# Values product of an attention kernel: from split operands to plain 4-byte floats, two key chunks in the two column halves of TensorE's array

**Profile.** How to read it: one execution, slowest core, us unless ns; L and a number is a source line. 1 busy time by engine, 2 the same in 40 slices (tenths; PEclk the granted TensorE clock), 3 DMA queues, 4 the chain that set the end, 5 groups by cost and what they waited for, 6 DMA issues and landing times. The chain is left out here.

```text
span 2284.2 us, 47615 instructions
## 1 busy us (share of the span) xinstructions
PE 2190.3 (96%) x12892; PEld 1840.5 (81%) x12892; DVE 1886.0 (83%) x3692; ACT 1599.2 (70%) x2831; POOL 1789.0 (78%) x1809
## 2 busy tenths in 40 slices
PE   3899999999999999999999999999999999995998
PEld 2688888888888888888888888888888888874787
DVE  5688888888888888888888888888888888876997
ACT  2577777777777777777777777777777777763665
POOL 2788888888888888888888888888888888754786
PEclk8899999999999999999999999999999999996999
DMA  4233333333333333333333233333333333201110
GB/s 152 86 98 110 109 91 98 110 98 87 97 110 100 105 110 97 110 101 93 104 108 93 85 106 110 95 110 104 102 110 96 92 110 105 80 19 55 39 46 29
DMA packets 126213, 214.79 MB, mean 94 GB/s; under 512 B 17218, under 2 KB 42562, under 8 KB 125924
## 3 DMA queue, kind: packets, MB, share of 16 engines
q1 hardware_dynamic: 126132, 214.25, 32.0%
q0 software_dynamic: 48, 0.13, 0.1%
HBM read 116.80 MB, written 30.41 MB: 64 GB/s over the span
## 5 line engine op out<-in xcount | busy, mean ns | idle before, releaser
L763 DVE TENSOR_TENSOR pt_lo<-t_ps,pt_hi 128x512 fp32r<-128x512 f32 x1024 | 695.1, 683 | 138.8 <-ACT pt_hi L703 123.6
L540 POOL TENSOR_SCALAR probs<-probs,rinv 128x1024 f32<-128x1024 f32 x512 | 576.6, 1126 | 209.5 <-DVE rinv L805 209.4
L703 ACT ACTIVATE pt_hi<-t_ps 128x512 fp32r<-128x512 f32 x1024 | 607.4, 597 | 96.3 <-PE t_ps L598 91.8
L727 ACT ACTIVATE probs<-s_ps,low 128x1024 f32<-128x1024 f32 x512 | 570.5, 1114 | 94.1 <-PE t_ps L598 94.0
L598 PE MATMUL t_ps<-ident,probs 128*128 128x128 f32 x4096 | 618.8, 274 | 17.9 <-POOL probs L540 14.3
L798 DVE CUSTOM_DVE_ANT_0 s_ps<-s_ps,mask_bias 128x1024 f32<-128x1024 f32 x512 | 626.1, 1223 | 9.6 <-PE s_ps L613 9.4
L598 PEld LDWEIGHTS t_ps<-ident,probs 128*128 128x128 f32 x4096 | 493.7, 141 | 158.2 <-DVE pt_lo L763 32.0
L626 PE MATMUL pv_ps<-pt_hi,v_stack 128*128 128x512 f32 x1024 | 448.3, 438 | 0.1
L627 PE MATMUL pv_ps<-pt_lo,v_stack 128*128 128x512 f32 x1024 | 403.2, 394 | 0.0
L613 PE MATMUL s_ps<-k_stack,q_hi 128*128 128x512 f32 x1024 | 364.5, 437 | 0.0
L613 PE MATMUL s_ps<-k_stack,q_lo 128*128 128x512 f32 x1024 | 322.0, 396 | 0.0
(11 more groups left out here) (145 smaller groups left out, 3999.6 us busy)
## 6 DMA issues: line engine op xcount, KB each, us to landing
raw<-in_ctxT SPq DMA_DIRECT2D x128, 256.0 KB, 3.5
q_hi<-q_pair_hi SPq DMA_DIRECT2D x256, 128.0 KB, 3.2
q_lo<-q_pair_lo SPq DMA_DIRECT2D x256, 128.0 KB, 2.6
raw<-xn_scratch SPq DMA_DIRECT2D x64, 256.0 KB, 3.7
y_sb<-y_scratch SPq DMA_DIRECT2D x32, 512.0 KB, 4.1
y_scratch<-y_sb SPq DMA_DIRECT2D x32, 512.0 KB, 2.7
raw<-in_wq SPq DMA_DIRECT2D x32, 256.0 KB, 2.6
raw<-in_wk SPq DMA_DIRECT2D x32, 256.0 KB, 4.4
```

The lines of the kernel that those rows point to most:

```text
L540: pool.tensor_scalar(tile, tile, rinv[:, t:t + 1], 1.0, ALU.mult, ALU.mult).then_inc(normed, 1)
L703: act.activation(pt_hi[:, c % 4], t_ps[:, r], ACT.Copy).then_inc(t_hi, 1)
L727: act.activation(probs[:, t % (2 * QT)], s_ps[:, t % 2], ACT.Exp, bias=low[:, t:t + 1], scale=-1.0, accum_out=rowsum[:, t:t + 1]).then_inc ...
L763: dve.tensor_tensor(pt_lo[:, c % 4], t_ps[:, r], pt_hi[:, c % 4].bitcast(F32), ALU.subtract).then_inc(t_lo, 1)
```

**Timings so far.**

| what | value |
|---|---|
| time, median of 3 runs | 2281.41 us (2281.07 to 2281.44) |
| span of the profiled execution | 2284.2 us |
| PE (TensorE matmul) busy | 2190.3 us, 96% |
| PEld (TensorE weight load, beside PE) busy | 1840.5 us, 81% |
| DVE busy | 1886.0 us, 83% |
| POOL (GpSimd) busy | 1789.0 us, 78% |
| ACT busy | 1599.2 us, 70% |
| DMA queue of the transfers, share of 16 engines | 32.0% |

**Computes.**

```python
def _L0_xattn_ref(x, context, mask, Wq, Wkv, Wout, b_out):
    HEADS = 16
    DIM_HEAD = 64
    SCALE = DIM_HEAD ** (-0.5)
...
    q = x @ Wq.T
    kv = context @ Wkv.T
    k, v = jnp.split(kv, 2, axis=-1)
...
    sim = jnp.einsum('bhid,bhjd->bhij', q, k) * SCALE
    sim = jnp.where(mask[:, None, None, :], sim, max_neg)
    attn = jax.nn.softmax(sim, axis=-1)
    out = jnp.einsum('bhij,bhjd->bhid', attn, v)
    out = out.transpose(0, 2, 1, 3).reshape(B, Nq, HEADS * DIM_HEAD)
    return out @ Wout.T + b_out
...
x = x + _L0_xattn_ref(_layernorm(x, axis=-1), ctx_1024, mask_BxS2_bf1, L0_xattn_Wq, L0_xattn_Wkv, L0_xattn_Wout, L0_xattn_b_out)
x = x + _L0_ffn_ref(_layernorm(x, axis=-1), ...)
```

**Change tried.** Values and probabilities are no longer split. v_raw is copied once by GpSimd into v_now (float32), and the two transposed chunks of a slot are copied whole from PSUM into pt, the first by ACT, the second by DVE. A chunk's product is one plain float32 matmul with 64 weight columns; the even chunk writes rows 0 to 63 of pv_ps, the odd chunk rows 64 to 127, and the sum of the two is taken where the two partial sums were added before. The semaphores count accordingly: pv once a slot, taken once a chunk for each copying engine.

```diff
--- before.py
+++ after.py
@@ -285,9 +285,9 @@
         q_hi, q_lo = (sb(f"q_{x}", [P, QUAD, NQ], F32R) for x in ("hi", "lo"))
         k_st = sb("k_stack", [P, QUAD, NKV], F32R)
         v_raw = sb("v_raw", [P, KC, QUAD, DH])
-        v_st = sb("v_stack", [P, QUAD, KC, 2, DH], F32R)
+        v_now = sb("v_now", [P, QUAD, KC, DH])
         probs = sb("probs", [P, 2 * QT, NKV])
-        pt_hi, pt_lo = (sb(f"pt_{x}", [P, 4, NQ], F32R) for x in ("hi", "lo"))
+        pt = sb("pt", [P, 4, NQ])
         u_half, u_raw = sb("u_half", [P, NQ]), sb("u_raw", [P, PAIR, NQ])
         u_hi, u_lo = (sb(f"u_{x}", [P, PAIR, NQ], F32R) for x in ("hi", "lo"))
         y_sb = sb("y_sb", [P, QT, D])
@@ -310,14 +310,15 @@
         x_normed, y_added = sem("x_normed"), sem("y_added")
         tile_stored = sem("tile_stored")
         loaded = {j: sem(f"loaded_{j[0]}{j[2]}") for j in LOADS}
-        split = {k: sem(f"split_{k}") for k in PIECES}
+        split = {k: sem(f"split_{k}") for k in PIECES if k != "vs"}
         unit = {k: sem(f"unit_{k}") for k in PER_QUAD}
         unit_hi = {k: sem(f"unit_hi_{k}") for k in "kq"}
         done = {k: sem(f"done_{k}") for k in PER_QUAD}
         k_lo_a = sem("k_lo_a")
         scored, masked, exped = sem("scored"), sem("masked"), sem("exped")
         inverted, normed = sem("inverted"), sem("normed")
-        turned, t_hi, t_lo = sem("turned"), sem("t_hi"), sem("t_lo")
+        turned, taken = sem("turned"), [sem("taken_act"), sem("taken_dve")]
+        v_copied = sem("v_copied")
         pv = sem("pv")
         q_copied = [sem(f"q_copied{m}") for m in range(PAIR)]
         u_half_ready, u_ready = sem("u_half_ready"), sem("u_ready")
@@ -463,7 +464,7 @@
 
             kind, _, m = job
             if kind == "vs":
-                return v_raw[:, :, m], v_st[:, m, :, 0], v_st[:, m, :, 1]
+                return v_raw[:, :, m], v_now[:, m], None
             if kind == "us":
                 return u_raw[:, m], u_hi[:, m], u_lo[:, m]
             src = raw[:, LOADS.index(job) % RAW]
@@ -489,7 +490,7 @@
                 if kind == "vs":
                     if m == 0:
                         wait(pool, done["v"], i, 4, 4 * dn + 4)
-                    wait(pool, pv, i, 32, 32 * (dn - 1) + KC * (m + 1))
+                    wait(pool, pv, i, SLOTS, SLOTS * (dn - 1) + QT * (m + 1))
                     return
                 if kind == "us":
 
@@ -514,8 +515,9 @@
                         if is_first(i):
                             wait(pool, split[kind], i, 2 * PIECES[kind], 2 * (PIECES[kind] * dn + m))
                         stand_alone(pool, passed_pool)
-                        pool.tensor_scalar(hi, src, 1.0, 1.0, ALU.mult, ALU.mult).then_inc(split[kind], 1)
-                    for kind, dn, m in jobs if not is_first(i) else ():
+                        pool.tensor_scalar(hi, src, 1.0, 1.0, ALU.mult, ALU.mult)\
+                            .then_inc(v_copied if kind == "vs" else split[kind], 1)
+                    for kind, dn, m in [j for j in jobs if j[0] != "vs"] if not is_first(i) else ():
                         src, hi, lo = operands((kind, dn, m))
                         wait(pool, split[kind], i, 2 * PIECES[kind], 2 * (PIECES[kind] * dn + m) + 1)
                         pool.tensor_tensor(lo, src, hi.bitcast(F32), ALU.subtract).then_inc(split[kind], 1)
@@ -590,8 +592,7 @@
                 return last
 
             def transpose_chunk(i, dn, g, j, r):
-                c = KC * g + 2 * j + r
-                wait(pe, t_lo, i, 32, 32 * dn + c - 1)
+                wait(pe, taken[r], i, SLOTS, SLOTS * dn + QT * g + j)
                 if j == 0 and r == 0:
                     wait(pe, normed, i, SLOTS, SLOTS * dn + QT * (g + 1))
                 for t in range(QT):
@@ -618,13 +619,13 @@
                 for r in range(2):
                     c = KC * g + 2 * j + r
                     if not turns:
-                        wait(pe, t_lo, i, 32, 32 * dn + c + 1)
+                        wait(pe, taken[r], i, SLOTS, SLOTS * dn + QT * g + j + 1)
                     if j == 0 and r == 0:
                         wait(pe, u_ready, i, 4, 4 * dn + g)
-                        wait(pe, split["vs"], i, 8, 2 * (4 * dn + g + 1))
-                    lhsT = v_st[:, g, 2 * j + r].rearrange("p t d -> p (t d)")
-                    pe.matmul(pv_ps[:], lhsT, pt_hi[:, c % 4], start=c % KC == 0, stop=False)
-                    pe.matmul(pv_ps[:], lhsT, pt_lo[:, c % 4], start=False, stop=c % KC == KC - 1).then_inc(pv, 1)
+                        wait(pe, v_copied, i, QUAD, QUAD * dn + g + 1)
+                    last = pe.matmul(pv_ps[r * DH:(r + 1) * DH], v_now[:, g, 2 * j + r], pt[:, c % 4],
+                                     start=j == 0, stop=j == QT - 1)
+                last.then_inc(pv, 1)
 
             def ready(i, kind, dn, m):
 
@@ -692,21 +693,21 @@
                     act.activation(qp_hi[:], m_ps[:], ACT.Copy, scale=-DH ** -0.5).then_inc(unit_hi["q"], 1)
                 else:
                     if m == 0:
-                        wait(act, split["vs"], i, 8, 8 * dn)
+                        wait(act, v_copied, i, QUAD, QUAD * dn)
                     act.activation(v_raw[:, 2 * m:2 * m + 2].rearrange("p c h d -> p c (h d)"),
                                    m_ps[:].rearrange("p (c n) -> p c n", c=2), ACT.Copy).then_inc(done["v"], 1)
 
-            def chunk_hi(i, dn, g, j, r):
-                c = KC * g + 2 * j + r
+            def take_chunk(i, dn, g, j):
+                c = KC * g + 2 * j
                 wait(act, turned, i, 32, 32 * dn + c + 1)
-                wait(act, pv, i, 32, 32 * dn + c - 3)
-                act.activation(pt_hi[:, c % 4], t_ps[:, r], ACT.Copy).then_inc(t_hi, 1)
+                wait(act, pv, i, SLOTS, SLOTS * dn + QT * g + j - 1)
+                act.activation(pt[:, c % 4], t_ps[:, 0], ACT.Copy).then_inc(taken[0], 1)
 
             def body(i):
                 for s in range(SLOTS):
                     du, gu, ju = at_lag(s, U_LAG)
                     if ju == QT - 1 and valid(i, du):
-                        wait(act, pv, i, 32, 32 * du + KC * (gu + 1))
+                        wait(act, pv, i, SLOTS, SLOTS * du + QT * (gu + 1))
 
 
                         own, other = (slice(0, DH), slice(DH, P)) if gu % 2 == 0 else (slice(DH, P), slice(0, DH))
@@ -717,7 +718,7 @@
                         evacuate(i, *todo)
                     dt, gt, jt = at_lag(s, T_LAG)
                     if valid(i, dt):
-                        chunk_hi(i, dt, gt, jt, 0)
+                        take_chunk(i, dt, gt, jt)
                     de, ge, je = at_lag(s, 1)
                     if valid(i, de):
                         t = QT * ge + je
@@ -726,8 +727,6 @@
                             wait(act, turned, i, 32, 32 * de + KC * (ge - 1))
                         act.activation(probs[:, t % (2 * QT)], s_ps[:, t % 2], ACT.Exp, bias=low[:, t:t + 1],
                                        scale=-1.0, accum_out=rowsum[:, t:t + 1]).then_inc(exped, 1)
-                    if valid(i, dt):
-                        chunk_hi(i, dt, gt, jt, 1)
 
             run_loop(act, body, -1, STEPS)
 
@@ -757,11 +756,11 @@
                     dst = y_sb[:, 2 * m:2 * m + 2].rearrange("p t d -> p (t d)")
                     dve.tensor_tensor(dst, m_ps[:], dst, ALU.add).then_inc(done["o"], 1)
 
-            def chunk_lo(i, dn, g, j, r):
-                c = KC * g + 2 * j + r
-                wait(dve, t_hi, i, 32, 32 * dn + c + 1)
-                dve.tensor_tensor(pt_lo[:, c % 4], t_ps[:, r], pt_hi[:, c % 4].bitcast(F32),
-                                  ALU.subtract).then_inc(t_lo, 1)
+            def take_chunk(i, dn, g, j):
+                c = KC * g + 2 * j + 1
+                wait(dve, turned, i, 32, 32 * dn + c + 1)
+                wait(dve, pv, i, SLOTS, SLOTS * dn + QT * g + j - 1)
+                dve.tensor_copy(pt[:, c % 4], t_ps[:, 1]).then_inc(taken[1], 1)
 
             def body(i):
                 for s in range(SLOTS):
@@ -783,8 +782,6 @@
                     if todo and valid(i, todo[1]):
                         evacuate(i, *todo)
                     dt, gt, jt = at_lag(s, T_LAG)
-                    if valid(i, dt):
-                        chunk_lo(i, dt, gt, jt, 0)
                     if valid(i, 0):
                         wait(dve, scored, i, SLOTS, s + 1)
                         if s == 0:
@@ -804,7 +801,7 @@
                         wait(dve, exped, i, SLOTS, SLOTS * de + t + 1)
                         dve.reciprocal(rinv[:, t:t + 1], rowsum[:, t:t + 1]).then_inc(inverted, 1)
                     if valid(i, dt):
-                        chunk_lo(i, dt, gt, jt, 1)
+                        take_chunk(i, dt, gt, jt)
 
                     if s == X_STATS and valid(i, 1):
                         wait(dve, x_in, i, 16, 32)
```

**Estimate beforehand.** TensorE was taken to bound the attention stage. A slot's product goes from 1.01 us to 1.38 (1.28 for records, 0.1 for changing the array), 0.37 us more in each of 512 slots, 190 us in all: 2470 us, range 2240 to 2690.

**Effect.** Slower: a run takes 4.3% more time than it did.

The changed kernel takes 2378.59 us (median of 4 runs, 2375.71 to 2380.28) against 2281.24 us: the ratio is 1.0426, 95% interval 1.0412 to 1.0441. It is 97 us slower.

The account below looks back on a forecast made before the run.

Parts of the forecast that it names:

- The bound: Attention stage: TensorE, busy 995 us of 1000, is the bound; work taken from DVE, GpSimd and ACT gives nothing back.
- The rate: Values product: a plain 4-byte record at full clock was estimated at 0.21 us for 256 columns, 0.43 for 512.
- The half clock: First stage's plain matmuls, 0.40 us a record of 256 columns, were taken as run at half clock.
- the overlap: Values product: only the first half's second record and the second half's first run together, so three times 0.43, 1.28 us.
- the change of the array: Around each slot's values product: changing from the whole array to halves and back costs some 0.1 us.
- the 1.01 us taken for the product before: One slot's values product before the change: four passes, from 1002.60 us to the next work at 1003.61.
- sum for no overlap: Values product: four records one after another take 1.71 us, 0.8 us more a slot, about 2680 us in all.
- The other side: Values product: both halves run wholly together, 0.86 us in place of 1.01, kernel near 2210 us; faster had chance 0.2.

**Why the prediction was right in its direction and too high in its size.**

The forecast was 2470 us (2240 to 2690), slower with a chance of 0.77. The kernel takes 2378.6, so it lost 97 us where 189 were forecast.

**The main cause of the measured time.** TensorE has no time to spare in the attention stage (busy 995 of 1000 us before, 1000 after), and each slot now pays for changing the array from whole to column halves and back, some 0.28 to 0.36 us, while the product on halves saves only 0.07 us. The price, from median distances between matmul starts: the first record on halves comes 203 ns after the last transpose, where 109 is a transpose's own distance (0.09 us); the second pair comes 481 ns after the first in place of 429 (0.05); behind the last pair it takes 530 ns until the next start in place of 429 (0.10); and the second projection record comes 336 ns after the first in place of 225, or 223 in place of 116 where it is half as wide (0.11; 0.05 where transposes follow the product). Together 0.36 us. Against it stand 0.93 us for four fp32r passes of 0.233 before, and 0.86 us for two pairs of 0.429 now. The net, 0.28 us, is what a slot with a projection lost (277 ns over this stretch, at either width).

**That the price belongs to the halves is shown.** With plain 4-byte matmuls on the whole array neither delay is there (2649 us, because two plain matmuls then run one after the other); with halves in bf16 both stay (203 ns into the product; 338 and 224 ns to the second projection record). With the even chunk's matmul alone they stay too (202, and 335 and 222 ns), so one half in use is enough. The product cut in two places, with twice as many changes, took 2567 us, 189 more; the same cut on the whole array cost 43; the difference over 512 slots is 0.28 us a change and return, and the distances around the added place, which transposes follow, give 0.29. The Trainium skill, TensorEngine Tiling (Array Packing), Key Properties, says that changing the tiling mode, and not just the tile, drains TensorE. The trace agrees as far as each change costs time, 0.28 to 0.36 us for going and coming back; it doesn't show what the time is spent on.

**The bound was right.** The forecast said that relieving DVE, ACT and GpSimd would give nothing back. They fell by 173, 154 and 109 us in 1000, and TensorE stayed full. One part did come back, on a wait that the forecast put at nothing. In 59 of the 107 slots where transposes follow the product, the kernel before started them 0.14 to 0.15 us after GpSimd had finished scaling the probabilities, and later than the 0.235 us at which the next matmul starts otherwise; 20 us in all. One of them (start us, duration us, instruction):

```profile
1011.00 1.16 POOL L540 TENSOR_SCALAR probs<-probs,rinv 128x1024 f32<-128x1024 f32 x1
1011.08 0.68 DVE L763 TENSOR_TENSOR pt_lo<-t_ps,pt_hi 128x512 fp32r<-128x512 f32 x1
1011.66 0.39 PE L627 MATMUL pv_ps<-pt_lo,v_stack 128*128 128x512 f32 x1
1012.27 0.42 PEld L598 LDWEIGHTS t_ps<-ident,probs 128*128 128x128 f32 x4 [0.65 <-DVE pt_lo L763]
```

The last row names DVE's subtraction, but that ended at 1011.76, and the scaling at 1012.16; in all 59 the subtraction had been done for 0.5 us or more. In the changed kernel the scaling is done at least 0.6 us ahead of these transposes. Whether GpSimd's lighter work or TensorE's slower pace did that isn't separated. Since the wait is gone, the slots of this kind lost only about 0.03 us each.

**The rate was right.** The forecast took the first stage's plain matmuls as run at half clock, and so 0.43 us for a record of 512 columns at full clock. On the whole array 0.429 was measured, and 0.216 for 256 columns, at a granted clock of 1.00. The half clock was an inference from durations: the windows of the profile print 1.00 for that place too (20 to 26 us), but its first clock entry lies 25.2 us into the span. The durations bear the inference out, since 0.40 us for 256 columns is 1.9 times 0.216, and a weight load took 337 ns there and 190 in the whole-array kernel. The Trainium skill, FP8 and Floating Point Precision, TensorE Precision Notes, counts four passes for true FP32; two records of 0.43 us against 0.233 for one fp32r pass are 3.7 times, close to that.

**The step that failed: the overlap.** The forecast let only the second record of the even chunk meet the first of the odd one, three record times, 1.28 us. The four records run as two pairs, and the records of a pair start 7 ns apart; with the odd chunk left out the kernel took 2377.5 us, the same. So the term was two record times, 0.86 us. The Trainium skill, TensorE: Matmul & The Clock Gate, in the table of Why this matters for your kernels, has small outputs in separate column groups run at once; the trace agrees for plain 4-byte operands, with starts 7 ns apart.

**The term that was mis-sized: the change of the array.** Going from the whole array to halves and back was put at 0.1 us, by no row, and measured 0.28 to 0.36. So the errors partly cancel, which is luck: 0.43 us too much in the records, 0.26 too little at the edges, and 0.08 too little because the 1.01 us taken for the product before holds 0.08 of the last transpose. That leaves 0.09 us a slot, 47 us, of the 92 by which the forecast was high. Another 27 us lie in the 107 slots that lost 0.03 us each and not 0.28; the rest isn't assigned. The forecast's sum for no overlap is off as well: 0.8 us more in 512 slots gives 2691 us, and not 2680.

**The other side had the right mechanism and the wrong time.** The strongest way to a faster kernel that the forecast named was that both halves run wholly together, 2210 us. They do, and the kernel is slower all the same, since that sum put nothing at the edges.

**What stays open.** In the program the even chunk's matmul stands ahead of the odd one's, yet a record of each runs beside one of the other. What brings them in that order was not tried. How the 0.36 us divides between emptying the array and a weight load that can't be hidden isn't settled either, nor whether weights of 64 columns would cost it without the change to halves; no run separates the two.

**What to carry to other kernels.**

Two column halves do run together, but a kernel that goes to halves and back around each small product pays about 0.3 us each time, here a third of the product's own time: keep work on halves in long runs, or let every neighbour use the same shape. Joining products into longer runs isn't free either: with two slots joined 86 us of that price fell away and some 75 us of new waits of TensorE stood in the trace, since heavy and light slots took turns. When a product is moved to another shape of the array, count the distances between starts on both sides of it, and not its own time: that was 1.01 us before and after.

**What was not expected of the hardware.**

- Leaving out one of the two matmuls on halves changed the kernel's time by 1 us of 2378.6: the second half is free once the first runs.
- The entry price hardly depends on what ran before: 203 ns after a transpose (109 on the whole array), 319 after a score pass (232), so 94 and 87 ns. Behind the product, the second of the next matmuls comes some 110 ns late where they are projection passes and 55 where they are transposes.
- Halves in bf16 took 337 ns for 512 columns where an fp32r pass of the whole array takes 233 (a bf16 pass on the whole array wasn't run): if bf16 takes as long, the edge makes up almost a third of such a short product.
